# Head-mixing attention: the second head mixing as two row tiles of 64 rows, with its copies and the mixed queries on other engines

### Which function is being tuned?

```python
q = apply_rope(q)
k = apply_rope(k)
logits = jnp.einsum('bhid,bhjd->bhij', q, k) * SCALE
logits = jnp.einsum('bhij,gh->bgij', logits, Wpre)
attn = jax.nn.softmax(logits, axis=-1)
attn = jnp.einsum('bhij,gh->bgij', attn, Wpost)
out = jnp.einsum('bhij,bhjd->bhid', attn, v)
out = out.transpose(0, 2, 1, 3).reshape(b, n, DIM)
return out @ Wout.T + bout
```

### What was edited?

- The rows of a group are ordered token by token, 16 heads each, where they were ordered head by head, 8 tokens each. Tokens 0 to 3 lie on partitions 0 to 63 and tokens 4 to 7 on partitions 64 to 127.
- The mixing matrix is cut to the 64 columns of four tokens, held once on each half of the partitions. `mix` runs 48 matmuls with 64 rows of the array and 64 moving columns each, alternately on the upper and the lower rows; each half writes a PSUM bank of its own, and both banks are finished at the end of the group.
- ACT copies one bank, in one copy of 512 columns; DVE copies the other, between its row maximum and `low_p`.
- GpSimd makes `q_full`, `q_hi` (a product with ones) and `q_lo`; DVE has no part of the queries any more.
- The transposes of the next batch's input write beside `psO`, where they wrote beside the projected output; they wait for the copy of `psO` and no longer for the addition to `x`.
- The constants `w_post` and `same_token` are loaded in 16 small DMAs in place of 2.

```diff
+RT = 2
+GR = GI // RT
+RW = P // RT
...
-        q_full = sb("q_full", [P, KC, HEADS, GI])
+        q_full = sb("q_full", [P, KC, GI, HEADS])
+        one = sb("one", [P, KC])
...
-        wp_hi = sb("wp_hi", [P, P], F16)
-        wp_lo = sb("wp_lo", [P, P], F16)
+        wp_hi = sb("wp_hi", [P, RW], F16)
+        wp_lo = sb("wp_lo", [P, RW], F16)
...
-        psO = ps("o", [P, KC, P])
+        psO2 = ps("o", [P, 2, KC, P])
         psX = ps("xo", [P, 2, DIM])
+        psO, psT = psO2[:, 0], psO2[:, 1]
...
-            def high_q(b, k, slot):
-
-                src = qT[:, :, bass.ds(k * GI, GI)].unsqueeze(2).broadcast_to([P, KC, HEADS, GI])
-                weights = wpre[:, :, :].unsqueeze(3).broadcast_to([P, KC, HEADS, GI])
-                dve.wait_ge(logits_done, free(b * GROUPS + k))
-                nc.vector.tensor_tensor(q_hi[:, slot].rearrange("p c (g i) -> p c g i", i=GI), src, weights, ALU.mult).then_inc(q_hi_done, 1)
+            def copy_a2(n, k):
+                dve.wait_ge(mixed_done, n * 2 + 2 + 2 * SLOTS)
+                nc.vector.tensor_copy(a[:, :, :, bass.ds(k * GI + GR, GR)].rearrange("p j h i -> p (j h) i"),
+                                      psM[:, 1, :].rearrange("p (jh i) -> p jh i", i=GR)).then_inc(a2_done, 1)
...
                 if left >= 2:
                     row_max(n + 2, ahead)
+                copy_a2(n, k)
                 if left >= 1:
                     low_p(n + 1, (slot + 1) % SLOTS)
-                if left >= SLOTS:
-                    high_q(b, t * TG + k + SLOTS, slot)
                 if left >= 2:
                     row_sum(n + 2, ahead)
...
                 nc.gpsimd.tensor_tensor(q_full[:, :, :, :], src, weights, ALU.mult).then_inc(q_full_done, 1)
+                pool.wait_ge(logits_done, free(n))
                 pool.wait_ge(q_full_done, n + 1)
+                whole = q_full[:, :, :, :].rearrange("p c i g -> p c (i g)")
+                nc.gpsimd.tensor_tensor(q_hi[:, slot], whole, one[:, :].unsqueeze(2).broadcast_to([P, KC, P]), ALU.mult).then_inc(q_hi_done, 1)
                 pool.wait_ge(q_hi_done, made(n))
...
+                if after_tile(t, first) and slot == 0:
+                    copy_o(b, t - 1)
+                copy_a(n, k)
                 if left >= 2:
                     softmax_exp(n + 2, (slot + 2) % SLOTS)
-                copy_a(n, k, 1)
-                if left >= 2:
                     high_p(n + 2, (slot + 2) % SLOTS)
-                if after_tile(t, first) and slot == 0:
-                    copy_o(b, t - 1)
...
             def mix(n, slot):
                 pe.wait_ge(p_lo_done, made(n))
-                for half in range(2):
-                    pe.wait_ge(a_done, free2(n * 2 + half))
-                    for j in range(4):
-                        keys = slice(half * 512 + j * P, half * 512 + (j + 1) * P)
-                        out = psM[:, half, j * P:(j + 1) * P]
-                        nc.tensor.matmul(out, p_hi[:, slot, keys], wp_hi[:, :], start=True, stop=False)
-                        nc.tensor.matmul(out, p_hi[:, slot, keys], wp_lo[:, :], start=False, stop=False)
-                        last = nc.tensor.matmul(out, p_lo[:, slot, keys], wp_hi[:, :], start=False, stop=True)
-                    last.then_inc(mixed_done, 1)
+                pe.wait_ge(a_done, free(n))
+                pe.wait_ge(a2_done, free(n))
+                rows = [slice(r * RW, (r + 1) * RW) for r in range(RT)]
+                for j in range(BT):
+                    keys = slice(j * P, (j + 1) * P)
+                    out = slice(j * RW, (j + 1) * RW)
+                    for r in range(RT):
+                        nc.tensor.matmul(psM[:, r, out], p_hi[rows[r], slot, keys], wp_hi[rows[r], :], start=True, stop=False)
+                    for r in range(RT):
+                        nc.tensor.matmul(psM[:, r, out], p_hi[rows[r], slot, keys], wp_lo[rows[r], :], start=False, stop=False)
+                    for r in range(RT):
+                        last = nc.tensor.matmul(psM[:, r, out], p_lo[rows[r], slot, keys], wp_hi[rows[r], :], start=False, stop=True)
+                        if j == BT - 1:
+                            last.then_inc(mixed_done, 1)
...
             def transpose_next(b, t):
...
-                if not (isinstance(t, int) and t == 0):
-                    pe.wait_ge(x_ready, b * BT + t + 1)
+                pe.wait_ge(oT_ready, b * BT + t + 1)
                 for c in range(KC):
-                    last = nc.tensor.transpose(psX[:, 1, c * P:(c + 1) * P], xn[:, c * P:(c + 1) * P], g.ident[:, :])
+                    last = nc.tensor.transpose(psT[:, c, :], xn[:, c * P:(c + 1) * P], g.ident[:, :])
```

More of the change, by code:

```diff
@@ L479, in talking_heads @@
         wpost16 = stage[:, 9728:9744]
-        samet = stage[:, 9744:9872]
-        wpost = stage[:, 9872:10000].rearrange("p (g i) -> p g i", i=GI)
+        samet = stage[:, 9744:9744 + RW]
+        wpost = stage[:, 9872:9872 + RW].rearrange("p (g i) -> p g i", i=GR)
         psL = ps("logits", [P, 2, SEQ])
         psM = ps("mixed", [P, 2, 512])
-        psO = ps("o", [P, KC, P])
+        psO2 = ps("o", [P, 2, KC, P])
         psX = ps("xo", [P, 2, DIM])
+        psO, psT = psO2[:, 0], psO2[:, 1]
         const_in = sem("const_in")
@@ L521, in talking_heads @@
         v_ready = sem("v_ready")
+        one_set = sem("one_set")
         q_full_done = sem("q_full_done")
@@ L531, in talking_heads @@
         a_done = sem("a_done")
+        a2_done = sem("a2_done")
         p_hi_done = sem("p_hi_done")
@@ L546, in talking_heads @@
         free2 = lambda n: n + 1
-        CONSTS = 11
+        CONSTS = 9 + 2 * GI
         UNITS = [("k", 0, 0), ("k", 1, 0), ("k", 0, 1), ("k", 1, 1), ("q", 0, 0), ("q", 1, 0), ("q", 0, 1), ("q", 1, 1)]
@@ L594, in _ @@
                              (bout[:, :], bc(b_out)),
-                             (wpost16, w_post), (samet, same_token),
                              (wabs, bc(w_post_all))):
                 sp.dma_start(dst, src).then_inc(const_in, 16)
+            for i in range(GI):
+                rows = slice(i * HEADS, (i + 1) * HEADS)
+                sp.dma_start(wpost16[rows, :], w_post.rearrange("(g i) h -> i g h", i=GI)[i]).then_inc(const_in, 16)
+                own = same_token[i, :].rearrange("(h r i) -> h r i", r=RT, i=GR)[:, i // GR, :]
+                sp.dma_start(samet[rows, :].rearrange("p (h i) -> p h i", i=GR), own.partition_broadcast(HEADS)).then_inc(const_in, 16)
             for h in range(HEADS):
@@ L613, in _ @@
         def _(dve):
-            for sem_ in (q_hi_done, top_done, max_done, sum_scaled, rsum_done, p_lo_done):
+            for sem_ in (top_done, max_done, sum_scaled, rsum_done, p_lo_done):
                 dve.sem_inc(sem_, SLOTS)
             dve.sem_inc(x_ready, 1)
+            dve.sem_inc(a2_done, 1)
             def rope(b, u):
@@ L687, in next_low @@
                 cols = bass.ds(t * P, P)
-                nc.vector.tensor_tensor(xT_lo[:, :, cols], psX[:, 1, :].rearrange("p (c i) -> p c i", c=KC),
+                nc.vector.tensor_tensor(xT_lo[:, :, cols], psT,
                                         xT_hi[:, :, cols].bitcast(F32), ALU.subtract).then_inc(xT_lo_ready, 1)
@@ L787, in _ @@
             rope(0, 3)
-            nc.vector.tensor_tensor(wpost, wpost16.unsqueeze(2).broadcast_to([P, HEADS, GI]),
-                                    samet.rearrange("p (g i) -> p g i", i=GI), ALU.mult).then_inc(const_ready, 1)
+            nc.vector.tensor_tensor(wpost, wpost16.unsqueeze(2).broadcast_to([P, HEADS, GR]),
+                                    samet.rearrange("p (g i) -> p g i", i=GR), ALU.mult).then_inc(const_ready, 1)
             nc.vector.tensor_reduce(wmax[:, :], wabs, AX_X, ALU.max, apply_absolute_value=True).then_inc(const_ready, 1)
@@ L812, in _ @@
                 values(b, 0)
-                dve.wait_ge(rotated, unit_of(b, EARLY))
-                for k in range(SLOTS):
-                    high_q(b, k, k)
                 for t2 in range(1, PAIRS_V):
@@ L831, in _ @@
             pool.sem_inc(q_built, SLOTS)
-            weights = wpre[:, :, :].unsqueeze(3).broadcast_to([P, KC, HEADS, GI])
+            pool.sem_inc(q_hi_done, SLOTS)
+            nc.gpsimd.memset(one[:, :], 1.0).then_inc(one_set, 1)
+            pool.wait_ge(one_set, 1)
+            weights = wpre[:, :, :].unsqueeze(2).broadcast_to([P, KC, GI, HEADS])
             def add_turned(b, u):
@@ L850, in build_q @@
                 n = b * GROUPS + k
-                src = qT[:, :, bass.ds(k * GI, GI)].unsqueeze(2).broadcast_to([P, KC, HEADS, GI])
+                src = qT[:, :, bass.ds(k * GI, GI)].unsqueeze(3).broadcast_to([P, KC, GI, HEADS])
                 pool.wait_ge(q_built, n + SLOTS)
                 nc.gpsimd.tensor_tensor(q_full[:, :, :, :], src, weights, ALU.mult).then_inc(q_full_done, 1)
+                pool.wait_ge(logits_done, free(n))
                 pool.wait_ge(q_full_done, n + 1)
```

(39 more changed lines are left out.)

### Where does the old version spend its time?

One profiled execution on the slowest core, in us unless ns is written; L12 is line 12 of the kernel. 1 busy time (PEld: TensorE's weight loads), 2 busy tenths in 40 slices (PEclk: granted clock), 3 DMA queues, 4 the chain that ended last, 5 costly groups with the idle time before them and its releaser, 6 DMA issues. The chain is left out here.

```text
span 3834.3 us, 84681 instructions
## 1 busy us (share of the span) xinstructions
PE 3426.8 (89%) x31748; PEld 2282.9 (60%) x31748; DVE 2447.3 (64%) x4795; ACT 2164.3 (56%) x3153; POOL 1131.7 (30%) x1378
## 2 busy tenths in 40 slices
PE   3796999999999999999999999999983896888878
PEld 1574666666666666666666666666651674544436
DVE  6413767767677677766777667767756315466567
ACT  2221677777577777757777758878861221244431
POOL 1532333323333233232333333323320524300015
PEclk7798999999999999999999999999996798999989
DMA  4332000000000000000000000000002332000001
GB/s 140 89 78 54 1 3 1 1 1 3 13 3 1 1 3 1 2 13 2 3 1 1 3 3 3 1 1 3 1 16 84 97 70 76 1 1 0 0 1 44
DMA packets 72362, 79.05 MB, mean 21 GB/s; under 512 B 12336, under 2 KB 67168, under 8 KB 72160
## 3 DMA queue, kind: packets, MB, share of 16 engines
q1 hardware_dynamic: 59936, 60.12, 5.0%
q0 software_dynamic: 12288, 17.05, 2.7%
HBM read 51.72 MB, written 29.62 MB: 21 GB/s over the span
## 5 line engine op out<-in xcount | busy, mean ns | idle before, releaser
L650 DVE TENSOR_REDUCE at_top<-at_logits 128x1 f32<-128x1024 f32 x512 | 627.1, 1225 | 411.0 <-PE at_logits L1037 410.4
L925 ACT COPY at_a<-at_mixed 128x512 f32 (+1 forms) x1024 | 593.6, 580 | 379.4 <-PE at_mixed L1050 341.1
L1037 PE MATMUL at_logits<-at_k_hi,at_q_hi 128*128 128x512 f16 x2048 | 785.5, 384 | 10.1 <-DVE at_tb L631 7.2
L1037 PE MATMUL at_logits<-at_k_lo,at_q_hi 128*128 128x512 f16 x2048 | 785.2, 383 | 0.0
L1037 PE MATMUL at_logits<-at_k_hi,at_q_lo 128*128 128x512 f16 x2048 | 784.0, 383 | 0.0
L915 ACT ACTIVATE at_p_full<-at_logits,at_nmax,at_iscale 128x1024 f32<-128x1024 f32 x512 | 617.1, 1205 | 190.4 <-DVE at_nmax L652 190.4
L1048 PE MATMUL at_mixed<-at_wp_hi,at_p_hi 128*128 128x128 f16 x4096 | 712.9, 219 | 2.9 <-DVE at_p_lo L664 2.9
L1049 PE MATMUL at_mixed<-at_wp_lo,at_p_hi 128*128 128x128 f16 x4096 | 712.5, 219 | 0.0
L1050 PE MATMUL at_mixed<-at_wp_hi,at_p_lo 128*128 128x128 f16 x4096 | 712.4, 219 | 0.0
L856 POOL TENSOR_TENSOR at_q_lo<-at_q_full,at_q_hi 128x256 f16<-128x256 f32 x512 | 343.6, 671 | 1237.1 <-DVE at_q_hi L645 1229.3
L664 DVE SCALAR_TENSOR_TENSOR at_p_lo<-at_p_full,at_rsum,at_p_hi 128x1024 f16<-128x1024 f32 x512 | 660.1, 1289 | 4.9 <-ACT at_p_hi L921 4.9
(11 more groups left out here) (269 smaller groups left out, 4208.0 us busy)
## 6 DMA issues: line engine op xcount, KB each, us to landing
moe_x_wdown<-in_W_down SPq DMA_DIRECT2D x16, 640.0 KB
rows_scratch<-moe_r_rows SPq DMA_DIRECT2D x2, 4224.0 KB, 14.2
moe_x_wup<-in_W_up SPq DMA_DIRECT2D x8, 682.0 KB, 5.1
moe_r_x<-in_x SPq DMA_DIRECT2D x8, 512.0 KB, 9.8
at_x<-x_scratch SPq DMA_DIRECT2D x4, 1024.0 KB, 5.4
x_scratch<-at_x SPq DMA_DIRECT2D x32, 128.0 KB, 1.7
moe_r_x<-x_scratch SPq DMA_DIRECT2D x8, 512.0 KB, 8.7
last_x_residual<-x_scratch SPq DMA_DIRECT2D x8, 512.0 KB, 8.7
```

Source lines behind the costliest of these rows:

```text
L650: nc.vector.tensor_reduce(top[:, slot:slot + 1], psL[:, slot % 2, :], AX_X, ALU.max, negate=True).then_inc(top_done, 1)
L925: nc.scalar.copy(a[:, half * 4:half * 4 + 4, :, bass.ds(k * GI, GI)], psM[:, half, :].rearrange("p (j g i) -> p j g i", j=4, g=HEADS)).the ...
L1037: last = nc.tensor.matmul(psL[:, slot % 2, keys], left[:, slot, c, :], right[:, c, keys], start=k == 0, stop=k == 5)
```

### What were the times without the change?

| what | value |
|---|---|
| median of 3 runs | 3834.59 us (3828.92 to 3835.47) |
| profiled execution, its own time | 3836.07 us |
| its span | 3834.3 us |
| mean granted TensorE clock | 0.948 of full speed |
| PE busy | 3426.8 us (89%) |
| PEld (weight loads) busy | 2282.9 us (60%) |
| DVE busy | 2447.3 us (64%) |
| ACT busy | 2164.3 us (56%) |
| POOL busy | 1131.7 us (30%) |

### What was expected?

TensorE set the pace in the attention steps, and DVE would take over after the change. Savings of 195 us (steps), some 56 us (transposes' wait) and perhaps 20 us (DVE's slack) gave 270 us, to 3565 us, range 3480 to 3880 us.

### Did it help?

New time over old: 0.9742, so faster.

The changed kernel took 3735.28 us (median of 4 runs, 3733.88 to 3736.41) beside 3835.03 us for the kernel before (4 runs, 3828.92 to 3838.27): the ratio is 0.9742, with a 95% interval of 0.9725 to 0.9758. That is 100 us less, where 270 us less had been forecast.

What follows compares the result with a forecast made beforehand.

Steps and rivals of the forecast that it cites:

- the mix: TensorE's mixing matmuls in each attention step: two row tiles running at the same time cut them from 1.34 to about 0.7 us.
- DVE's shorter steps: Attention steps: DVE takes over as the pace at 3.55 us for 3.93 us, saving 0.38 us in 512 steps, 195 us.
- the start of a tile: DVE's slack during the attend gives perhaps 20 us more.
- the transposes: Transposes of the next batch's input: their wait on the addition goes, 50.3 us in the stretch shown, some 56 us in all.
- The fear that the loads of 128 columns would hold each matmul at 55 ns: Mix: 48 matmuls at 55 ns add 1.3 us a step, about 4450 us; slower by over 0.2% had chance 0.25.
- the exchange of a query for a copy: DVE's step: loses the queries (0.46 us), gains a copy of 512 PSUM columns (some 0.65 us), counted as plus 0.2 us.
- the 3.3 us that the forecast gave TensorE: TensorE's attention step with the mix at about 0.7 us: 3.3 us needed, where a step took 3.93 us.

### Why was the prediction wrong?

The direction was right, and so was the mechanism inside the steps: two row tiles at once shorten the mix, and DVE becomes the engine that sets the pace. The gain was 100 us, not 270 us, and it came from another place than the sum had it. DVE's shorter steps, forecast at 195 us, gave 57 us; the start of a tile, forecast to win 20 us, lost 43 us; the transposes, forecast at 56 us, gave 80 us. That the last term came out larger, by an effect that the forecast did not have, was luck, and it hid a part of the other two misses.

**The main cause of the measured 100 us is the transposes, not the mixing.** With only the transposes' new place in PSUM, and their earlier start, put into the kernel before, the time fell by 80 us, to 3753.6 us. The mixing in row tiles, the copies and the queries together gave 19 us on top of that; what they give without the transposes' move was not run. The forecast had 56 us for the transposes' wait. The term was too small by the clock: after these waits TensorE's granted clock fell to its lower level of 1.2 GHz for some 3 us in 14 of 21 tiles (logits 0.43 us apart in place of 0.22 us), 23.8 us in all, and without the waits not once.

**The mix: nearly right.** It was forecast at 0.7 us; pairs start 0.03 us apart, and the first pair to the last takes 0.67 us. Up to the first of the logits it is 0.81 us, where it was 1.34 us. With all matmuls of one row tile ahead of all of the other, the 48 took 1.28 us, and the kernel 3904 us. The fear that the loads of 128 columns would hold each matmul at 55 ns did not come true: with their loads the single ones started 27 ns apart.

**DVE's step, the term that was mis-sized first.** The forecast was 3.55 us a step in place of 3.93 us, 195 us for 512 steps. A step in which DVE is never idle and no operation runs longer than usual takes 3.65 us, and the mean of the twelve steps of a tile behind its first four is 3.78 us. In the ordinary ones DVE's own work is the pace, and TensorE waits for it. The forecast took the mean wait of 0.79 us from 3.93 us, though an ordinary step waited only 0.66 us, and put 0.2 us for the exchange of a query for a copy; the query had filled 0.34 us of the step and the copy fills 0.71 us, 0.61 us to the start of `low_p` and 0.10 us ahead of it: 3.93 - 0.66 - 0.34 + 0.71 = 3.64 us. DVE's ordinary step in the kernel before shows the 0.66 us and the 0.34 us (from `q_hi` to the next start):

```profile
1601.87 1.23 DVE L650 TENSOR_REDUCE at_top<-at_logits 128x1 f32<-128x1024 f32 x1 [0.66 <-PE at_logits L1037]
...
1603.26 1.28 DVE L664 SCALAR_TENSOR_TENSOR at_p_lo<-at_p_full,at_rsum,at_p_hi 128x1024 f16<-128x1024 f32 x1
1604.45 0.42 DVE L645 TENSOR_TENSOR at_q_hi<-at_qT,at_wpre 128x256 f16<-128x256 f32 x1
1604.79 0.15 DVE L657 TENSOR_SCALAR at_sum_part<-at_prob_sum 128x1 f32<-128x1 f32 x1
...
1605.80 1.23 DVE L650 TENSOR_REDUCE at_top<-at_logits 128x1 f32<-128x1024 f32 x1 [0.66 <-PE at_logits L1037]
```

The steps above 3.65 us are of two kinds. In some, `low_p` (the low half of the probabilities) takes 1.50 to 1.55 us in place of 1.28 us while GpSimd is at work, as in these lines of the timeline after. The one that starts second is the one that lasts longer: `low_p` starts inside `q_lo`, which takes its usual 0.67 us, and `q_full` starts inside `low_p` and takes 1.37 us, where it takes 0.62 us otherwise.

```profile
1786.11 0.67 POOL L870 TENSOR_TENSOR at_q_lo<-at_q_full,at_q_hi 128x256 f16<-128x256 f32 x1
1786.31 1.55 DVE L676 SCALAR_TENSOR_TENSOR at_p_lo<-at_p_full,at_rsum,at_p_hi 128x1024 f16<-128x1024 f32 x1
1786.97 1.37 POOL L864 TENSOR_TENSOR at_q_full<-at_qT,at_wpre 128x256 f32<-128x256 f32 x1 [0.19 <-POOL at_q_lo L870]
```

The Trainium skill ("SBUF — State Buffer", section "Who interferes with whom") says that a DVE instruction with two inputs in SBUF contends with a GpSimd instruction that reads SBUF; the trace agrees, with 1.55 against 1.28 us. The others are the steps where the program's loop of four steps starts over, 0.3 to 0.7 us longer; before the change those were 3.93 us like the rest. What makes them longer was not tried, and stays open. In all, the twelve steps give 57 us over 32 tiles (47.16 less 45.38 us each); the forecast had counted its gain in all sixteen.

**Even without DVE's copy the step would not have been the 3.3 us that the forecast gave TensorE.** With DVE's copy cut to 4 columns the undisturbed step was 3.50 us and the kernel 3635 us: each change between whole-array and row-tile matmuls costs about 0.09 us, twice a step, a term that the sum did not have. The Trainium skill ("TensorEngine Tiling (Array Packing)", section "Key Properties") says that a change of the tiling mode drains TensorE; the trace agrees in kind, with starts 0.31 us apart for 0.22 us going in and 0.12 us for 0.03 us coming out.

**The start of a tile, the step that failed.** The forecast had DVE win some 20 us there from its slack during the attend. It lost instead: the first four steps of a tile take 25.39 us against 24.04 us in the kernel before with only the transposes moved, 43 us over 32 tiles. DVE now has to copy a bank of the mix that stands behind the attend, so it sits idle for 6.35 us where it had work to do ahead; the variance for the next batch comes later, GpSimd holds its next query back behind the root of that variance, and with three operations to a query instead of two TensorE then waits 2.35 us for it (the last of the three also takes 1.69 us beside `low_p`, in place of 0.67 us). With the root moved one step later, behind the next query, and nothing else, the kernel took 3669 us, 66 us less: most of what the mixing had won in the steps had gone into this wait, and without it the mixing, copies and queries are worth 85 us (3754 less 3669). The last batch, which has no next batch to prepare, agrees: from its first row maximum to its last it takes 536.2 us in the changed kernel and 561.1 us with the transposes alone, while each batch ahead of it takes 567.2 to 567.8 us against 564.0 us.

The accounts agree: 80 us for the transposes and 57 us for the steps, less 43 us at the start of the tiles, are 94 of the 100 us.

### What carries over to other kernels?

When the engine at the limit is made faster, price the next engine's step operation by operation in one ordinary step, not from a mean that has the tile starts in it, and ask where in its program order each new operation waits: an operation that waits for the far side of a long block makes everything behind it late. A small part of a change (here a PSUM region and one wait) can be worth more than its main idea, so run each part alone. A wait on TensorE can cost more than its own length, if the granted clock falls behind it.

### What did the runs show of the hardware?

- Matmuls with 64 rows and 64 moving columns, each with its own load of 128 columns, start 27 ns apart in one row tile, and pairs in two row tiles 29 ns apart: the second tile came almost free.
- A change between 128-row and 64-row matmuls cost about 0.09 us each way, nearly 0.2 us of a 3.5 us step.
- DVE's `low_p` and GpSimd's products of the queries held each other up, and the one that started second lost: 1.55 us for 1.28 us in `low_p`, 1.37 us for 0.62 us in `q_full`.
- With idle times of 2.45 to 2.69 us the granted clock of TensorE fell in 14 tiles and not in 7: after the wait of 2.45 us that ended at 942.72 us in the kernel before logits started 0.43 us apart, after one of 2.69 us that ended at 1753.66 us 0.22 us apart.
